# An LSTM kernel's opening: later loads issued on the landing of the one ahead, and the first batch's gathers in fours paced by landing

## What was changed

SyncE waits for the coordinates of the first batch before it issues the load of Wih1, and then issues Wih1, Whh1 and W3 each after the one ahead has landed. W3 is loaded in two halves with a semaphore each, and its two readers wait for the halves. On GpSimd each step's four gathers wait until the four gathers of the step ahead have landed; before, they waited for those of two steps ahead. The embedding's gathers wait for all region rows of the first four steps, and the second four of them for the first four.

```diff
+        w1_in, w2_in, w3_in, b3_in = (sem("w1_in"), [sem("w2_in0"), sem("w2_in1")],
+                                       [sem("w3_in0"), sem("w3_in1")], sem("b3_in"))
...
             load(coords[:, 0:GR, :], coord_rows[:, 0:GR, :], coords_in)
+
+            sp.wait_ge(coords_in, DMA)
             for i, k in ((1, "Wih1"), (2, "Whh1")):
                 load(w_nat[i][:, :, :], d[k].rearrange("(m p) k -> p m k", p=P), w_in[i])
-            load(w3[:, :, :], d["W3"].rearrange("(k p) n -> p k n", p=P), w3_in)
+                sp.wait_ge(w_in[i], DMA)
+            w3_rows = d["W3"].rearrange("(k p) n -> p k n", p=P)
+            for half in range(2):
+                blocks = slice(half * (K2 // 2), (half + 1) * (K2 // 2))
+                load(w3[:, blocks, :], w3_rows[:, blocks, :], w3_in[half])
+                sp.wait_ge(w3_in[half], DMA)
             load(b3_row[:, :], d["b3"].rearrange("(a n) -> a n", a=1).partition_broadcast(P)[:, 0, :], b3_in)
...
                     pool.wait_ge(idx_ready, 1)
                     for t in range(PAIR_WIN):
-                        if t >= 2:
-                            pool.wait_ge(rows_first_in[t % 2], GR * DMA)
+                        if t > 0:
+                            pool.wait_ge(rows_first_in[(t - 1) % 2], (1 + (t - 1) // 2) * GR * DMA)
                         gather_steps(t, t + 1, False, rows_first_in[t % 2])
                     pool.wait_ge(small_put, 1)
+                    pool.wait_ge(rows_first_in[1], 2 * GR * DMA)
                     for g in range(0, GR, 2):
-                        pool.wait_ge(rows_first_in[g // 2], 2 * GR * DMA)
+                        if g > 0:
+                            pool.wait_ge(emb_rows_in, 2 * g * DMA)
                         gather_emb(g, g + 2)
...
             def sum_head_bias():
 
-                dve.wait_ge(w3_in, DMA)
+                for half in range(2):
+                    dve.wait_ge(w3_in[half], DMA)
...
             def product_head(a):
-                pe.wait_ge(w3_in, DMA)
                 pe.wait_ge(w12_put, K2) if a == 0 else pe.wait_ge(emb_gates_odd_put, 3)
                 for k in range(K2):
+                    if a == 0 and k % (K2 // 2) == 0:
+                        pe.wait_ge(w3_in[k // (K2 // 2)], DMA)
```

More of the change, by code:

```diff
@@ L332, in build @@
         week_tbl_in, b1_in = sem("week_tbl_in"), sem("b1_in")
-        w1_in, w2_in, w3_in, b3_in = sem("w1_in"), [sem("w2_in0"), sem("w2_in1")], sem("w3_in"), sem("b3_in")
+        w1_in, w2_in, w3_in, b3_in = (sem("w1_in"), [sem("w2_in0"), sem("w2_in1")],
+                                       [sem("w3_in0"), sem("w3_in1")], sem("b3_in"))
         rows_first_in = [sem("rows_even_in"), sem("rows_odd_in")]
```

## What the kernel has to compute

```python
rp = concatenate([region_tbl[region_idx], poi_tbl[poi_idx]], -1)          # (2048, 10, 12)
nv = concatenate([rp @ W_rp + b_rp, coords @ W_co + b_co], -1)             # (2048, 10, 40)
conv = elu(conv_general_dilated(nv, conv_w, (1,), 'VALID') + conv_b)       # (2048, 8, 32)
emb = tanh(concatenate([car_tbl[car_idx], week_tbl[week_idx], time_tbl[time_idx]], -1))   # (2048, 27)
x = concatenate([conv, broadcast(emb)], -1)                                # (2048, 8, 59)
h = lstm(x, Wih0, Whh0, bih0, bhh0)     # gates i, f, g, o; H = 256
h = lstm(h, Wih1, Whh1, bih1, bhh1)
return ((h[:, -1, :] @ W1 + b1) @ W2 + b2) @ W3 + b3                       # (2048, 512)
```

## The kernel as it stood

| what | value |
|---|---|
| time, median of 3 | 1085.92 us (1084.91 to 1085.97) |
| profiled execution: its time, its span | 1085.23 us, 1083.4 us |
| PE / DVE / ACT / POOL busy | 98% / 69% / 47% / 30% |
| granted TensorE clock | 1.00 |
| chain that ended last: PE, DVE, DMA | 89%, 5%, 1% |
| POOL's indirect DMAs of region rows (L570), all batches | 160, mean 1028 ns |
| DMA, 28 to 32 us | 358 GB/s, engines' share 1.09 |
| DMA, 36 to 40 us | 77 GB/s, engines' share 0.91 |
| W3's load (2048 KB), from issue to landing | 15.0 us |
| first matmul of the first cell begins | 54.81 us |

### Profiler output for the unedited kernel

How to read it: one execution, slowest core, us unless ns; L and a number is a source line. 1 busy time by engine, 2 the same in 40 slices (tenths; PEclk the granted TensorE clock), 3 DMA queues, 4 the chain that set the end, 5 groups by cost and what they waited for, 6 DMA issues and landing times.

```text
span 1083.4 us, 14328 instructions
## 1 busy us (share of the span) xinstructions
PE 1063.6 (98%) x4899; PEld 508.8 (47%) x4899; DVE 742.2 (69%) x1148; ACT 510.9 (47%) x738; POOL 324.9 (30%) x338
## 2 busy tenths in 40 slices
PE   7899999999999999999999999999999999999998
PEld 6654444444445444444445444444444444444444
DVE  5778786665767587666867767667676857666553
ACT  2556444444555444434554454345554544444432
POOL 7650255625420065533440045552450000000000
PEclk9999999999999999999999999999999999999999
DMA  9510010000101001000011001000010101000001
GB/s 249 140 24 1 2 32 3 2 1 2 31 1 39 2 11 25 2 1 1 12 21 40 1 5 31 3 2 1 2 31 1 40 1 30 1 0 1 1 1 39
DMA packets 32168, 22.59 MB, mean 21 GB/s; under 512 B 20239, under 2 KB 24423, under 8 KB 32103
## 3 DMA queue, kind: packets, MB, share of 16 engines
q1 hardware_dynamic: 20848, 20.53, 6.7%
q0 software_dynamic: 9984, 1.12, 2.4%
q10 hardware_dynamic: 1271, 0.08, 0.1%
HBM read 11.21 MB, written 4.19 MB: 14 GB/s over the span
## 4 chain that ended last, share of the span: by engine, by line
PE 89%; DVE 5%; issue 2%; SPq 1%; ACT 1%; DMA 1%; DVEq 0%; ACTq 0%
PE acc L1355 50%; PE acc L1346 28%; PE acc L1337 5%; PE aux L1457 2%; PE acc L1190 2%; SPq L443 1%; DVE neg_part L1009 1%; PE aux L1270 1%; PE aux L1205 1%; PE aux L1304 1%; DMA w<-in_L_rec_W 1%; DVE gates L1036 1%; ACT gates L747 0%; DVE h_full L1083 0%; DVE row_max L871 0%
## 5 line engine op out<-in xcount | busy, mean ns | idle before, releaser
L1355 PE MATMUL acc<-h_part,wh 128*128 128x512 f16 (+1 forms) x2688 | 656.2, 380 | 1.6 <-DVE h_part L1087 1.6
L1355 PEld LDWEIGHTS acc<-h_part,wh 128*128 128x128 f16 x2688 | 245.0, 98 | 322.0 <-issue 55.8
L1346 PE MATMUL acc<-h_part,wh 128*128 128x512 f16 (+1 forms) x1488 | 358.5, 379 | 0.0
L747 ACT ACTIVATE gates<-acc,gate_bias,unscale 128x512 f32<-128x512 f32 x254 | 196.4, 777 | 319.5 <-PE acc L1355 300.4
L747 ACT ACTIVATE gates<-gates,gate_bias,unscale 128x512 f32<-128x512 f32 x242 | 189.1, 811 | 147.0 <-DVE gates L1036 146.1
L1346 PEld LDWEIGHTS acc<-h_part,wh 128*128 128x128 f16 x1488 | 144.6, 98 | 177.1 <-issue 4.8
L570 POOL DMA_INDIRECT feat<-in_L_rec_region_tbl,region_idx x160 | 164.5, 1028 | 167.7 <-PE acc L1355 137.3
L1036 DVE TENSOR_TENSOR gates<-acc,emb_gates 128x512 f32<-128x512 f32 x242 | 160.8, 686 | 46.6 <-PE acc L1355 39.9
L570 POOL DMA_INDIRECT feat<-in_L_rec_poi_tbl,poi_idx x120 | 122.1, 1017 | 112.1 <-PE acc L1355 99.9
L1337 PE MATMUL acc<-x_in,wx 96*128 96x512 f32 (+1 forms) x248 | 137.3, 560 | 2.8 <-DMA x_in<-conv_hi 1.6
L1083 DVE TENSOR_TENSOR h_full<-gates,tanh_c 128x512 f32<-128x512 f32 x120 | 82.7, 689 | 75.3 <-ACT tanh_c L752 73.0
(11 more groups left out here) (149 smaller groups left out, 346.9 us busy)
## 6 DMA issues: line engine op xcount, KB each, us to landing
out<-y SPq DMA_DIRECT2D x16, 256.0 KB, 2.1
x_in<-conv_hi SPq DMA_DIRECT2D x56, 64.0 KB, 2.0
feat<-in_L_rec_region_tbl,region_idx POOLq DMA_INDIRECT x160, 2.3
w<-in_L_rec_W SPq DMA_DIRECT2D x2, 1024.0 KB, 7.6
w_nat<-in_L_rec_Whh SPq DMA_DIRECT2D x2, 1024.0 KB, 12.6
w<-in_L_rec_W SPq DMA_DIRECT2D x1, 2048.0 KB, 15.0
feat<-in_L_rec_poi_tbl,poi_idx POOLq DMA_INDIRECT x120, 2.4
x_in<-conv_lo SPq DMA_DIRECT2D x28, 64.0 KB, 2.0
```

What stands on the lines that cost most here:

```text
L747: nc.scalar.activation(gates[layer][:, j, g, :], source, ACT.Tanh if g == GATE_G else ACT.Sigmoid, bias=gate_bias[:, layer, m:m + 1], scal ...
L1346: mm = nc.tensor.matmul(bank, wh[:, 1, a, c, rows], h_part[0][:, s.write_slot, b, c, :], start=(c == 0 and a == b == HI), stop=(s.first an ...
L1355: mm = nc.tensor.matmul(bank, wh[:, own_w, a, c, rows], h_part[layer][:, s.read_slot, b, c, :], start=False, stop=(c == HK - 1 and a == LO))
```

## Measured

Change in run time: +1.1%.

The changed kernel takes 1098.22 us (median of 6 runs, 1095.72 to 1099.94), against 1086.02 us for the kernel before in runs beside it: a ratio of 1.0108, 95% interval 1.0093 to 1.0123. It is 12.2 us slower by the medians and 11.7 by the ratio. The profiled execution took 1096.86 us with a span of 1095.0 us.

What follows compares the result with a forecast made beforehand. It took the opening's chain through TensorE and VectorE to bound the first cell; paced gather rounds put the embedding's turn at 49.8 us against 46.6 allowed: 1085.9 + 3.2 = 1089.1 us. Predicted 1089.0, between 1086.2 and 1092.0.

Steps and rivals of the forecast that it cites:

- the price of a paced round: Opening gathers: a round of four paced by landing costs about 8.1 us for region rows, 6.0 for embedding rows.
- Direction and place: Before the first LSTM cell: landings between gathers delay it, nothing wins it back; slower by over 0.2%, chance 0.65.
- The cost of a region round: Opening region gathers: 3.8 us of issue, 4.3 to land, about 8.1 a round; fourth round landed at 37 us.
- The embedding's rounds: After the region rounds: two rounds of 6.0 us, landing in 2.2 with quieter memory, ending at 49.1 us.
- The clock: TensorE's granted clock in the opening: the prediction has no term or size for it.
- Spreading those loads out removes no wait on the chain: Opening: Wih1, Whh1 and W3 had landed before their readers came, so spacing their loads gains nothing on the chain.
- the last half of W3: SyncE's loads in the opening: its wait for this half estimated to end near 44 us.
- The stores of the convolution's result: SyncE's x_in stores of 48.6 us: could be pushed back by a microsecond, overlapping with the embedding's delay.
- The way to the other side: Opening: gathers land in 2.2 us throughout, embedding ready at 41 us, less contention: 1085.0 us; faster by over 0.2%, chance 0.05.
- this slack: Embedding's turn on TensorE: done at 45.4 us, could be as late as 46.6 without moving the weight turns of 47.2.

## Afterwards

### Why the prediction was wrong

The main cause of the loss is that the opening batch's gathers land in series. Between each four stands the landing of the slowest of the four before, and six such rounds put off the turn of the embedding from 45.4 to 56.8 us. With the gathers' waits alone and the loads as before, the kernel is 10.3 us slower; with the loads one by one alone it is 4.2 slower; both together make 12.2. The step that failed is the price of a paced round. The forecast had four of 8.1 us and two of 6.0; they took 10.1, 9.3, 11.1, 6.7, 8.2 and 6.1. Beside it, the lowered clock of TensorE was left out.

- **Direction and place: right.** The forecast was slower, through landings between the gathers ahead of the first cell, with nothing won back later. From the first cell to the end are 1028.6 us before and 1029.0 after.
- **The cost of a region round: mis-sized.** It was taken as 3.8 us of issue and 4.3 us to land, the median over all gathers from 0 to 70 us, quiet ones among them. A round ends with its slowest gather, and the first three rounds lie in the loaded stretch: their last landings took 5.8, 5.3 and 5.8 us, and the rounds 10.1, 9.3 and 11.1. In the third, 1.3 us more went into issuing, with two gathers of 1.98 and 1.23 us in place of 0.94. Only the fourth, whose last gather was issued late in a load, was cheap, with 2.2 us to land. The region rows had landed at 41.2 us and not at 37.
- **The embedding's rounds: mis-sized.** They were taken as 6.0 us each in a quiet memory. The first took 8.2 us (4.2 to land), since SyncE's small loads, put off behind W3, came just then; the second 6.1. With the late start they ended at 56.1 and not at 49.1 us. With the loads as before, the first embedding round's wait is 1.9 us shorter and the embedding is turned 1.7 us earlier.
- **The clock: left out of the sum.** TensorE idled 5.2 us ahead of the embedding's turn, and the granted clock was 0.50 from 56 to 60 us; the two turns behind the gap took 1.12 and 5.30 us. With filler matmuls in that gap they took 0.60 and 3.74, and the way from there to the first cell 7.4 us in place of 9.2; in four other kernels, where TensorE had its full clock again by the embedding's turn, it was 7.5. The Trainium skill, page "TensorE: Matmul & The Clock Gate", section "Part 1: The HAM clock gate (the "warmup" mystery)", has the lower clock as the idle state and the full one as what activity releases; the trace agrees, with 1.00 in all these stretches before.
- **"Spreading those loads out removes no wait on the chain": right, but it adds one.** The forecast put the last half of W3 near 44 us and looked only at SyncE's later stores. TensorE wants the first half at 38.5 us and the second 3.6 us later. With the loads alone changed it waits 3.6 us for the first. The product then takes 1.6 us more, mostly at the lowered clock that the gap left (0.57 from 41 to 45 us), and the kernel is 4.2 us slower. In the full change that wait is hidden, as the region rows hold TensorE until 41.3 us and the product begins at 44.5. The stores of the convolution's result, for which a microsecond was feared, began at 54.8 and not at 48.6 us, right behind their convolution (its last cast to conv_hi ended at 54.2), and TensorE did not wait for them ahead of the first cell.
- **The way to the other side, gathers that land in 2.2 us throughout because loads are spaced: it didn't happen.** A load of 1 MB is in flight nearly without a pause from 23.6 to 45.6 us, and the landing that starts the next load and the one that starts the next round come close together. A gather issued at 29.14, 0.14 us ahead of Whh1's load, had landed at 34.95, and the load by 35.14. With Wih1's load held back until the region rows were in, GpSimd's idle time at the end of that round fell from 5.1 to 1.6 us.

In sum, the embedding's turn was 11.4 us late. Of these 1.9 cost nothing: from that turn to the first cell were 9.4 us before, with idle time of 1.2 us ahead of the turn of Wih1 and of 1.05 for VectorE's low part of the weights, and 7.5 where the turn came late and at full clock. The forecast had 1.2 for this slack. The lowered clock adds 1.8, and the first cell began 11.2 us late.

### What to carry to other kernels

A wait for landing between small transfers costs the landing of the slowest one, and where that one is issued at the start of a large load it is about the load's own time: price a round by the last landing in that stretch, not by a median over the profile. Before loads are put in series, write down for each when its reader wants it, also where the reader has no wait in the trace: it had none only because the load was early. Two parts that each put off the same point don't add up (10.3 and 4.2 alone, 12.2 together), so each is measured alone before one of them is called free. And when an operation takes longer, look at the granted clock of its stretch before a load is blamed.

### What the hardware showed that was not expected

A gather of a few KB took 5.8 us to land when it was issued 0.14 us ahead of a load of 1 MB. One issued 3.8 us into such a load took 2.2 us, as did one with no load beside it. Loads one by one gave the gathers hardly a faster landing than loads in one stream: the last gathers of the first three rounds landed in 5.8, 5.3 and 5.8 us, and with the loads as before in 6.0, 6.2 and 6.2.

The lowered clock did not end at the same point in kernels that differ little. In the change TensorE idled for 5.7 us, worked from 41.3 on and had the full clock again from 44. With only the region rows' gathers paced it idled for 5.8 us, worked without a pause from 41.65 on, and had 0.50 until 51 us, so that its head product took 9.9 us and not 7.1. What sets this stays open.

Most gathers took 0.94 us to issue. Those that took 1.7 us or more, up to 2.9, all started between 22.9 and 26.9 us, also in the kernel with no large load behind the coordinates (1.70 and 1.92 us). That stretch holds VectorE's three operations on the point indices (poi_all, poi_hot), 1.5 us each. In five kernels the first of these long issues ended 0.11 or 0.12 us after one of the first two of them (25.58 after 25.46 us in the kernel before). With the gathers' waits alone no gather was being issued while those two ran, and none took over 1.1 us there. That points to VectorE and not to the loads; it isn't shown, as no run moved these operations.
